# Two transposing transfers (O and h) moved one step later in SyncE's program

## The edit

Three constants in the schedule of SP are raised by one, from 15, 23 and 33 to 16, 24 and 34. In step s SP issues first the transfer of unit s-2 and then those of O and h, so each of these now stands behind one more transfer of p (that of unit 14, 22 and 32 of the batch). TensorE, ScalarE, VectorE and GpSimd keep their programs.

```diff
-TURN_O_AT = (15, 23)
+TURN_O_AT = (16, 24)
 WO_AT = (18, 26)
...
 H_LO_AT = 32
-TURN_H_AT = 33
+TURN_H_AT = 34
 ROUTE_AT = 36
```

## The computation

```python
def _L0_xattn_ref(x1, x2, Wq1, Wk1, Wv1, Wk2, Wv2, Wo, bo):
    ...
    k = jnp.concatenate([k1, k2], axis=1)
    v = jnp.concatenate([v1, v2], axis=1)
    sim = jnp.einsum('bihd,bjhd->bhij', q1.astype(jnp.float32), k.astype(jnp.float32)) * scale
    attn = jax.nn.softmax(sim, axis=-1)
    out = jnp.einsum('bhij,bjhd->bihd', attn, v)
    out = out.reshape(B, N1, h * d)
    return out @ Wo + bo
...
    h = (x - mu) / jnp.sqrt(var + LN_EPS) * ln_gamma + ln_beta
    ...
    shared_out = jax.nn.silu(jnp.einsum('btd,fd->btf', h, sw1)) @ sw2.T
    probs = jax.nn.softmax(h @ router_w.T, axis=-1)
    ...
    return shared_out + routed_out
...
x = x + _L0_xattn_ref(_layernorm(x, axis=-1), ctx_1024, ...)
x = x + _L0_ffn_ref(_layernorm(x, axis=-1), ...)
```

## Baseline

| | before |
|---|---|
| time, median of 3 runs | 870.0 us (868.88 to 873.3) |
| profiled execution, its own time | 870.99 us |
| span in the profile | 869.3 us |
| busy: TensorE, VectorE, ScalarE, GpSimd | 79%, 80%, 66%, 66% |
| transfers of the queue of SP, share of 16 DMA engines | 74.1% |
| SP waiting for the low parts of p | 166.0 us, 153 times |
| SP waiting for the low part of O | 36.3 us, 16 times |
| SP waiting for the low part of h | 21.2 us, 13 times |
| TensorE waiting for pt (matmul and weight load) | 47.7 + 36.6 us |

### Profiler output for the unedited kernel

The page is one execution under the profiler, slowest core; times in us unless marked ns, Lnnn a source line. Parts: engine busy times, 40 slices in busy tenths (PEclk is TensorE's granted clock), DMA queues, the critical chain, the costliest instruction groups (busy, mean ns, idle before and its releaser), DMA issues.

```text
span 869.3 us, 22036 instructions
## 1 busy us (share of the span) xinstructions
PE 689.0 (79%) x7664; PEld 478.6 (55%) x7664; DVE 692.3 (80%) x1334; ACT 575.4 (66%) x1252; POOL 573.2 (66%) x590
## 2 busy tenths in 40 slices
PE   0688879888989898979888888879897655388874
PEld 0445646555756566656656565656565433266552
DVE  2677978798989899898989898989897732478774
ACT  1488787777878787878787777677876612144442
POOL 2056676969688888879696969596979844133333
PEclk9999998998999898999998989898998765599998
DMA  7179979898998989897979997979898741366652
GB/s 241 43 196 189 185 137 179 141 188 150 178 169 152 182 153 184 152 184 144 185 141 190 145 184 145 178 136 195 149 164 151 140 86 37 77 142 148 148 146 45
DMA packets 390772, 132.08 MB, mean 152 GB/s; under 512 B 364665, under 2 KB 382982, under 8 KB 390664
## 3 DMA queue, kind: packets, MB, share of 16 engines
q1 hardware_dynamic: 386232, 117.96, 74.1%
q0 software_dynamic: 4432, 12.72, 4.7%
HBM read 26.26 MB, written 15.76 MB: 48 GB/s over the span
## 4 chain that ended last, share of the span: by engine, by line
POOL 27%; DVE 20%; PE 17%; issue 10%; DMA 10%; SPq 10%; ACT 5%; DVEq 0%; ACTq 0%; POOLq 0%
POOL p_hl L505 13%; DMA pt<-p_hl 7%; PE FB L308 7%; SPq L446 5%; DVE neg_max L806 4%; POOL g_hl L519 3%; PE S L1145 2%; POOL h L501 2%; POOL h L499 2%; PE O L308 2%; DVE gate L884 2%; SPq L448 2%; SPq L444 2%; POOL o_hl L510 2%; DVE tern L935 2%
## 5 line engine op out<-in xcount | busy, mean ns | idle before, releaser
L505 POOL TENSOR_TENSOR p_hl<-probs,p_hl 128x512 f16<-128x512 f32 x256 | 306.8, 1204 | 129.6 <-ACT p_hl L661 127.6
L654 ACT ACTIVATE probs<-S,neg_max 128x512 f32<-128x512 f32 x256 | 174.4, 681 | 45.9 <-POOL p_hl L505 23.3
L308 PE MATMUL O<-v_hl,pt 128*128 128x64 f16 x3072 | 134.1, 197 | 57.5 <-DMA pt<-p_hl 47.7
L661 ACT ACTIVATE p_hl<-probs 128x512 f16<-128x512 f32 x256 | 159.8, 624 | 21.7 <-DMA pt<-p_hl 21.5
L806 DVE TENSOR_REDUCE neg_max<-S 128x2 f32<-128x1024 f32 x128 | 155.6, 1216 | 20.6 <-PE S L1145 20.2
L308 PEld LDWEIGHTS O<-v_hl,pt 128*128 128x128 f16 x3072 | 123.1, 101 | 83.8 <-DMA pt<-p_hl 36.6
L308 PE MATMUL FB<-xt,w_hl 128*128 128x256 f16 x768 | 116.2, 303 | 18.5 <-DVE v_hl L802 6.2
L1145 PE MATMUL S<-k_hl,q_hl 64*128 64x512 f16 x768 | 113.0, 403 | 2.1 <-DVE v_hl L802 2.0
L308 PEld LDWEIGHTS FB<-xt,w_hl 128*128 128x128 f16 x768 | 75.4, 108 | 53.2 <-issue 15.4
L575 POOL DMA_INDIRECT out<-x_in,slot_idx x39 | 37.9, 971 | 79.1 <-DVE x_in L1047 77.7
L727 ACT ACTIVATE gate<-probs 128x512 f32<-128x512 f32 x39 | 24.6, 631 | 70.3 <-DVE probs L1024 70.3
(11 more groups left out here) (176 smaller groups left out, 1555.4 us busy)
## 6 DMA issues: line engine op xcount, KB each, us to landing
w_raw<-in_L_ffn_expert_w SPq DMA_DIRECT2D x16, 512.0 KB, 4.6
k_hl<-rows SPq DMA_DIRECT2D x39, 132.0 KB, 2.3
x_in<-in_x SPq DMA_DIRECT2D x16, 256.0 KB, 3.0
c_in<-in_ctx SPq DMA_DIRECT2D x16, 256.0 KB, 3.4
pt<-p_hl SPq DMA_TRANSPOSE x256, 3.6
rows<-rec SPq DMA_DIRECT2D x1, 2080.0 KB, 10.9
w_raw<-in_L_ffn_shared_w SPq DMA_DIRECT2D x2, 512.0 KB, 6.4
k_hl<-rows SPq DMA_TRANSPOSE x39, 3.0
```

The costliest lines, as they stand in the source:

```text
L308: last = nc.tensor.matmul(o, l, r, start=(start and n == 0), stop=(n == len(terms_) - 1))
L505: g.tensor_tensor(p_hl[u % 4][:, 1, :], probs[u % 3][:, :], p_hl[u % 4][:, 0, :], ALU.subtract)\
L654: a_(probs[u % 3][:, :], S2[u // 2 % 2][:, u % 2, :], ACT.Exp, bias=neg_max[:, u // 2 % 4, u % 2:u % 2 + 1], accum_out=sums[:, u % 32:u % ...
L661: a_(p_hl[u % 4][:, 0, :], probs[u % 3][:, :], ACT.Copy).then_inc(p_hi_ready, 1)
```

## Measured

Change in run time: +1.7%.

| | before | after |
|---|---|---|
| time, median | 871.65 us | 886.51 us |
| ratio, 95% interval | | 1.0169 (1.0135 to 1.0202) |
| span of the profiled execution | 869.3 us | 885.1 us |
| TensorE waiting for ht at the router | 13.3 us, 13 times | 44.7 us, 15 times |
| TensorE waiting for ot | 1.1 us, once | 28.1 us, 16 times |

The change costs 14.9 us. Only SP's program differs; the other engines have the same instructions in the same order. By SP's timeline the transfer of h starts at 121.27 us in the first batch and at 661.11 us in the fourteenth before, and at 125.21 and 677.15 us after. The thirteen batches between take 551.94 us in place of 539.84, 0.93 us more each on average. The loss is spread over the batches but not even: the delay grows in twelve of the thirteen and shrinks by 1.78 us in one.

The account below looks back on a forecast made before the run. It took hand-overs between in-order engines, with the chain through SP's transfer of p, as the bound. One microsecond in each of 16 batches, cut to 9 us, gave 879 us, range 866 to 892.

Parts of the forecast that it names:

- the right sign: For the whole kernel, the prediction held slower most likely, at 0.60, against 0.21 for no change and 0.19 for faster.
- pushes the p behind it by about 1.3 us: In SP, O's transfer leaves a gap and delays the p after it from about 325.4 to 326.7 us.
- the next p, pushed by 1.0 us: In SP behind h's pair, the p on the chain starts at about 332.5 us instead of 331.56, 1.0 us later.
- the work on TensorE that stands ahead of the unit whose p now goes first: On TensorE, 1.47 and 0.44 us of products with ot and ht come later, partly within idle time; nothing more counted.
- TensorE stand idle 2.36 us for the p on the chain: On TensorE, once in the batch read, it idles 2.36 us anyway, waiting for the chain's p transfer of 4.25 us.
- a little over half of 16 us, 9 us: Over 16 batches, one microsecond each is 16 us; 9 us kept, as the delay isn't on every batch's chain.
- The way to the other side: At h, TensorE waits for the unit gaining 1.5 us; half kept saves 12 us, giving 858 us; faster had chance 0.19.

## Afterwards

### Why the prediction had the right sign and too small a size

The main cause of the measured 14.9 us (ratio 1.0169, interval 1.0135 to 1.0202) is that the two transposing transfers of h now wait in SP for one more transfer of p (the attention weights of one unit), while TensorE, which works in order, needs h first. In a batch of the kernel after, the chain of waits runs from the low part of h through 1.12 us of the low part of p, 1.23 us of that p's transfer and 1.23 us of h's own issue to a landing of 3.85 us, and TensorE stands at the router's product until then. The chain goes through h's landing in eleven of the thirteen batches from the second on, and TensorE waits 44.7 us for h in all, in place of 13.3. With h alone moved the kernel took 883.8 us; with the router's product then put behind the product of the same step's unit on TensorE, 872.4 us, the time of before. There is a second cause, large enough by itself: with O alone moved, the kernel took 888.4 us. The two do not add up. Both end at TensorE's products around the router, once in a batch, and in most batches of the kernel after it is h that comes last there; that this is why they do not add up fits the runs and is not shown by one of its own.

Point by point:

- The prediction said that O's transfer, moved out of a gap of SP, pushes the p behind it by about 1.3 us, and it took this for a delay of the batch. This held. With both of a batch's transfers of O moved and h in place, the p behind the first one was ready at 334.16 us, found O's transfer in SP from 334.40 and started at 335.78, 1.38 us later than it could have; and SP had no gap left up to the p on the chain. The p on the chain waited 1.04 us for SP in place of 0.41 and took 4.84 us in place of 4.25, 1.22 us more. With only the first of the two transfers moved, the kernel took 887.4 us, 15.5 us more; with only the second, 872.7 us. Nothing shows that the cost is TensorE waiting in order for O: with the product with Wo put later on TensorE the kernel took 891.1 us, nothing back.
- It said that at h the next p, pushed by 1.0 us, is what costs. This step failed. With h moved and the router's product one place later on TensorE, that p still goes behind h, and the kernel takes 872.4 us against 872.75. Counted from the end of h's low part, that p did start about 1.2 us later, but it landed in 3.48 us in place of 4.69 (medians of the batches that have it on the chain). At h the cost is the late landing of h itself, so at h the right sign was luck.
- It counted nothing for the work on TensorE that stands ahead of the unit whose p now goes first, since 2.36 us of idle time were there to hide it, and it put no price on the later landing of h. This step failed too, and it is the one that hid the main cause. That idle time was the wait for a p; after the change the p had landed, and the wait was for h instead. From the end of h's low part to the router's product it took 7.72 us in place of 3.87. The Trainium skill, in "TensorE: Matmul & The Clock Gate" (the section "The mechanism"), says that matmuls start and end in program order. The trace agrees: with h alone moved TensorE stood idle for 4.45 us at the router while the two units of p behind it ran right after with no wait.
- It let TensorE stand idle 2.36 us for the p on the chain. That was misread: those 2.36 us ended with the p ahead of it, the one that gains, and for the p on the chain TensorE waited 0.29 us.
- It took a little over half of 16 us, 9 us, since the delay would not be on the chain in every batch. This term was mis-sized: O alone cost 15.7 us, 0.98 us a batch, and the whole change 14.9 us. That the whole change comes so near to 16 us is in part luck, as its chain runs through h and not through the pushed p. A second path stood ready wherever the first one gave way: when in the whole change the router's product was put later, 880.3 us remained, 8.5 us above before, with TensorE waiting for p again.
- The way to the other side was that the p that gains 1.5 us at h is the one TensorE waits for. The gain did come: TensorE's waits for p fell from 84.3 to 25.8 us in all. It bought nothing, because the router stands ahead of that unit on TensorE and took up the wait.

What stays open is whether O's cost is really smaller beside the moved h: it is 15.7 us alone (interval 1.0089 to 1.0218) and 8.5 us with h moved and the router put later (1.0055 to 1.0189). These intervals overlap, and no run tells the two apart. Nor does any run put the router's product or the product with Wo later on TensorE with the transfers in their old places, so what these places are worth by themselves is not known.

### What to carry to other kernels

When a transfer changes places in one engine's queue, look at the order in which the consumer, also in order, takes what lands: a transfer that is put behind another should not be needed first. Read the whole chain from producer to consumer for each transfer that moves, not only for the one that is on the chain now, and give idle time at the consumer no credit until it is known which transfer it waits for once the order has changed. Where two paths end at the same hand-over, the costs of delays to each do not add up, and undoing one of them shows the other.

### What the runs showed of the hardware

In this kernel a transposing transfer cost those behind it more than the time for which it held the queue. Moving one transfer that held SP for 1.3 us to the place ahead of the p on the chain cost 2.0 us a batch: 904.7 us against 872.75, ratio 1.0381 (1.0325 to 1.0438). The p behind it took 5.17 to 6.77 us to land, median 6.03, in twelve batches, where before it took 4.25 to 6.13, median 4.69, in eight. Why the landing is longer is not shown. The 16 DMA engines, which all these transfers share, were busy 0.91 of the time from 120 to 660 us before, so they may be what is full; no run tests it.

TensorE's clock moves as well. In one batch of the kernel before, TensorE idled from 332.40 to 334.76 us, and the granted clock was 0.50, the lower level of 1.2 GHz, from 334 to 340 us; twelve products of a unit then took 0.80 us in place of 0.51. With the weights' transfer moved the mean granted clock from 120 to 660 us fell from 0.93 to 0.90, and what part of the 2.0 us this makes is not separated. It does not explain the loss of the whole change: over the profiled execution the clock was 0.912 before and 0.928 after.
